# First cross attention of a four-layer block: the softmax denominators summed on Pool instead of by a matmul per key tile

## The diff under test

Pool adds up the tiles' probabilities of a batch element by element into a buffer `p_sum`, eleven additions per batch, each once the exponents of its tile are there. TensorE multiplies this sum by the ones once per batch, in the third slot of the next batch (`SUM_AT`), into a bank of the ring, and VectorE takes the reciprocal straight from that bank, one slot later than before. The exponents also wait until Pool has read the buffer that they overwrite, and ScalarE copies only the products out of PSUM.

```diff
--- before.py
+++ after.py
@@ -872,7 +872,7 @@
     ROWS = PARTS + 16
     P_BUFS, BUFS = 3, 3
     S_BANK, U_BANK, KV_BANK, RING_BANK = 0, 4, 5, 6
-    MAX_SLOTS, Y_AT = 10, 10
+    MAX_SLOTS, Y_AT, SUM_AT = 10, 10, 2
     CHUNKS = [(hp, m) for hp in range(H // 2) for m in range(NCH)]
 
     def max_at(k):
@@ -905,6 +905,8 @@
                     take(("turn", n + 1))
             if n >= 2 and n % 2 == 0 and k == Y_AT:
                 take(("y", n // 2 - 1))
+            if n >= 1 and k == SUM_AT:
+                take(("sum", n - 1))
 
     def bank_of(key):
         return KV_BANK if key in kv else RING_BANK + ring[key] % 2
@@ -963,7 +965,8 @@
         row_max = sb("row_max", [TP, H // 2])
         max_hi = sb("max_hi", [TP, H // 2], F32R)
         max_parts = sb("max_parts", [TP, H])
-        us = sb("us", [D, 2, QG])
+        p_sum = [sb(f"p_sum{j}", [KT, HQ]) for j in range(2)]
+        us = sb("us", [D, QG])
         inverse = sb("inverse", [D, QG])
         u_norm = sb("u_norm", [D, GH, TP])
         y_bias = sb("y_bias", [TP, D])
@@ -1023,6 +1026,11 @@
             def moved(eng, n):
                 eng.wait_ge(sg[f"moved_{n % BUFS}"], 6 * GR * DMA * (n // BUFS + 1))
 
+            def adds_before(s):
+
+                n, k = divmod(s - 1, NT)
+                return (NT - 1) * n + max(k, 1)
+
             @block.tensor
             def _(pe):
                 def prepare():
@@ -1097,13 +1105,17 @@
                         if n:
                             pe.wait_ge(sg["u_read"], n)
                     for g in range(GR):
-                        pe.matmul(ps[32 * g:32 * (g + 1), U_BANK, 0:QG], v[n % 2][:, k, 32 * g:32 * (g + 1)],
-                                  p[s % P_BUFS][:, g * QG:(g + 1) * QG], start=(k == 0), stop=(k == NT - 1))
+                        last = pe.matmul(ps[32 * g:32 * (g + 1), U_BANK, 0:QG], v[n % 2][:, k, 32 * g:32 * (g + 1)],
+                                         p[s % P_BUFS][:, g * QG:(g + 1) * QG], start=(k == 0), stop=(k == NT - 1))
+                    last.then_inc(sg["applied"], 1)
+
+                def add_up(n):
+                    pe.wait_ge(sg["summed"], (NT - 1) * (n + 1))
+                    pe_takes(pe, ("sum", n))
                     for g in range(GR):
-                        last = pe.matmul(ps[32 * g:32 * (g + 1), U_BANK, QG:2 * QG], c.ones[0:KT, 0:32],
-                                         p[s % P_BUFS][:, g * QG:(g + 1) * QG], start=False, stop=(k == NT - 1),
-                                         skip_group_check=True)
-                    last.then_inc(sg["applied"], 1)
+                        last = pe.matmul(ps[32 * g:32 * (g + 1), bank_of(("sum", n)), 0:QG], c.ones[0:KT, 0:32],
+                                         p_sum[n % 2][:, g * QG:(g + 1) * QG], start=True, stop=True)
+                    filled(last, ("sum", n))
 
                 def project(t):
                     pe.wait_ge(sg["u_made"], 2 * t + 2)
@@ -1128,6 +1140,8 @@
                             turn(n + 1)
                     if n >= 2 and n % 2 == 0 and k == Y_AT:
                         project(n // 2 - 1)
+                    if n >= 1 and k == SUM_AT:
+                        add_up(n - 1)
                     if 0 <= s - 1 < B * NT:
                         apply(s - 1)
 
@@ -1150,6 +1164,7 @@
                     act.wait_ge(sg["scored"], s + 1)
                     if s >= P_BUFS:
                         act.wait_ge(sg["applied"], s - P_BUFS + 1)
+                        act.wait_ge(sg["summed"], adds_before(s - P_BUFS + 1))
                     bank = S_BANK + 2 * (s % 2)
                     act.activation(two(p[s % P_BUFS][:]), halves(ps[0:KT, bank:bank + 2, :]), ACT.Exp,
                                    scale=scale).then_inc(sg["exp_done"], 1)
@@ -1173,7 +1188,7 @@
                     act.wait_ge(sg["applied"], NT * (n + 1))
                     if n:
                         act.wait_ge(sg["u_made"], n)
-                    act.activation(us[:], ps[:, U_BANK, 0:2 * QG].rearrange("p (i c) -> p i c", i=2), ACT.Copy).then_inc(sg["u_read"], 1)
+                    act.activation(us[:], ps[:, U_BANK, 0:QG], ACT.Copy).then_inc(sg["u_read"], 1)
 
                 def run(n, k):
                     if k == 1 and n >= 1:
@@ -1192,6 +1207,22 @@
             def _(pool):
                 for j in range(BUFS):
                     pool.memset(keys[j][PARTS:ROWS, :, :].bitcast(F32), 1.0).then_inc(sg["ones_made"], 1)
+                for n in range(B):
+                    total = p_sum[n % 2]
+                    for k in range(1, NT):
+                        s = n * NT + k
+                        pool.wait_ge(sg["exp_done"], s + 1)
+                        if k == 1:
+                            pool.wait_ge(sg["ones_made"], BUFS)
+                            if n:
+                                pool.wait_ge(sg["summed"], (NT - 1) * n)
+                            if n >= 2:
+                                wait_filled(pool, ("sum", n - 2))
+                            first = p[(s - 1) % P_BUFS]
+                        else:
+                            pool.wait_ge(sg["summed"], (NT - 1) * n + k - 1)
+                            first = total
+                        pool.tensor_tensor(total[:], first[:], p[s % P_BUFS][:], ALU.add).then_inc(sg["summed"], 1)
 
             @block.vector
             def _(dve):
@@ -1240,15 +1271,16 @@
                         negsel[:].rearrange("p (g a) c -> p g a c", a=2), ALU.mult), key)
 
                 def normalise(n):
-                    dve.wait_ge(sg["u_read"], n + 1)
+                    wait_filled(dve, ("sum", n))
                     if n:
                         dve.wait_ge(sg["u_made"], n)
-                    dve.reciprocal(inverse[:], us[:, 1, :]).then_inc(sg["inverted"], 1)
-                    dve.wait_ge(sg["inverted"], n + 1)
+                    was_read(dve.reciprocal(inverse[:], ps[:, bank_of(("sum", n)), 0:QG]), ("sum", n))
+                    wait_read(dve, ("sum", n))
+                    dve.wait_ge(sg["u_read"], n + 1)
                     if n >= 2 and n % 2 == 0:
                         wait_read(dve, ("y", n // 2 - 1))
                     dve.tensor_tensor(u_norm[:, :, (n % 2) * S:(n % 2 + 1) * S],
-                                      us[:, 0, :].rearrange("p (f q) -> p f q", q=S),
+                                      us[:].rearrange("p (f q) -> p f q", q=S),
                                       inverse[:].rearrange("p (f q) -> p f q", q=S), ALU.mult).then_inc(sg["u_made"], 1)
 
                 def add_y(t):
@@ -1286,7 +1318,7 @@
                             gather_max(n + 1)
                         if k == NT - 1:
                             finish_max(n + 1)
-                    if n >= 1 and k == 1:
+                    if n >= 1 and k == SUM_AT:
                         normalise(n - 1)
                     if n >= 2 and n % 2 == 0 and k == Y_AT:
                         add_y(n // 2 - 1)
```

## What the kernel has to compute

```python
Q = (query @ Wq + bq).reshape(b, sq, H, HD).transpose(0, 2, 1, 3)
KV = (key_value @ Wkv + bkv).reshape(b, sk, 2, H, HD)
K = KV[:, :, 0].transpose(0, 2, 1, 3)
V = KV[:, :, 1].transpose(0, 2, 1, 3)
scores = jnp.einsum('bhqd,bhkd->bhqk', Q, K) * scale
attn = jax.nn.softmax(scores, axis=-1)
out = jnp.einsum('bhqk,bhkd->bhqd', attn, V)
out = out.transpose(0, 2, 1, 3).reshape(b, sq, D)
return out @ Wo + bo
...
x = x + _L0_xattn_ref(_layernorm(x, axis=-1), ctx_1024, ...)
```

## Where the time went without the edit

| | |
|---|---|
| time before | 3555.4 us, median of 3 (3551.06 to 3555.67) |
| profiled execution: time, span | 3547.1 us, 3545.3 us |
| busy over the span | TensorE 82%, VectorE 62%, ScalarE 50%, Pool 22% |
| ones matmuls (L1103), first and last start | 95.0 us and 633.3 us |
| busy from 288 to 352 us, of 64 us | TensorE 58.2, VectorE 39.4, ScalarE 28.0, Pool 0.0 us; granted clock 1.00 |

### Profiler output for the unedited kernel

How to read it: one execution, slowest core, us unless ns; L and a number is a source line. 1 busy time by engine, 2 the same in 40 slices (tenths; PEclk the granted TensorE clock), 3 DMA queues, 4 the chain that set the end, 5 groups by cost and what they waited for, 6 DMA issues and landing times. The chain is left out here.

```text
span 3545.3 us, 54013 instructions
## 1 busy us (share of the span) xinstructions
PE 2916.5 (82%) x18577; PEld 2316.2 (65%) x18577; DVE 2196.0 (62%) x5899; ACT 1760.8 (50%) x3732; POOL 768.1 (22%) x567
## 2 busy tenths in 40 slices
PE   4898899588688559999999984395799999998366
PEld 2455555366466449999999973174688887877266
DVE  4556565453463418888888863511788888886664
ACT  1344444232132148888888751032677777775036
POOL 1000000110020012111111000000766666663052
PEclk9999999778777779999999996597899999999678
DMA  3343432003102331000110000025211111110076
GB/s 96 88 106 93 112 87 52 6 2 91 32 1 77 76 115 39 22 23 30 30 30 26 11 7 12 12 63 153 72 61 57 58 61 48 61 54 15 10 184 156
DMA packets 151500, 206.71 MB, mean 58 GB/s; under 512 B 17915, under 2 KB 119204, under 8 KB 150732
## 3 DMA queue, kind: packets, MB, share of 16 engines
q1 hardware_dynamic: 143052, 173.92, 17.5%
q0 software_dynamic: 8192, 29.48, 3.2%
HBM read 144.93 MB, written 16.06 MB: 45 GB/s over the span
## 5 line engine op out<-in xcount | busy, mean ns | idle before, releaser
L737 POOL TENSOR_TENSOR sb_p<-sb_side_rows,sb_mask_rows 112x500 f32<-112x500 f32 x384 | 507.1, 1359 | 738.9 <-DMA sb_mask_rows<-mask 559.7
L770 DVE TENSOR_TENSOR sb_pt_lo<-ps,sb_pt_hi 125x448 fp32r<-125x448 f32 x800 | 495.8, 620 | 243.3 <-ACT sb_pt_hi L679 241.6
L685 ACT ACTIVATE sb_p<-sb_p,sb_less_max 112x500 f32<-112x500 f32 (+1 forms) x768 | 548.2, 714 | 74.1 <-DVE sb_less_max L789 74.0
L679 ACT ACTIVATE sb_pt_hi<-ps 125x448 fp32r<-125x448 f32 x800 | 433.7, 542 | 281.6 <-PE ps L546 279.4
L546 PEld LDWEIGHTS ps<-sb_ident,sb_p 112*125 112x125 f32 x3200 | 461.2, 188 | 94.2 <-issue 50.6
L546 PE MATMUL ps<-sb_ident,sb_p 112*125 112x112 f32 x3200 | 474.5, 270 | 29.7 <-DVE sb_pt_lo L770 27.2
L534 PE MATMUL ps<-sb_ct_hi,sb_q_hi 128*112 128x500 f32 (+2 forms) x896 | 382.7, 427 | 32.9 <-DVE sb_ct_lo L757 18.6
L1218 DVE TENSOR_REDUCE sb_part_max<-ps 112x1 f32<-112x500 f32 x384 | 244.9, 674 | 201.5 <-PE ps L1081 199.6
L535 PE MATMUL ps<-sb_ct_hi,sb_q_lo 128*112 128x500 f32 (+2 forms) x896 | 325.7, 364 | 0.0
L536 PE MATMUL ps<-sb_ct_lo,sb_q_hi 128*112 128x500 f32 (+2 forms) x896 | 325.3, 363 | 0.0
L1154 ACT ACTIVATE sb_p<-ps 125x896 f32<-125x896 f32 x192 | 176.1, 917 | 265.0 <-PE ps L1056 264.5
(11 more groups left out here) (315 smaller groups left out, 5215.2 us busy)
## 6 DMA issues: line engine op xcount, KB each, us to landing
sb_keys<-sb_k_high SPq DMA_DIRECT2D x128, 187.5 KB, 3.8
qk<-sb_qk_a SPq DMA_DIRECT2D x8, 1792.0 KB, 6.6
sb_q_lo<-qk SPq DMA_DIRECT2D x32, 448.0 KB, 3.3
sb_w<-f_w SPq DMA_DIRECT2D x48, 256.0 KB, 3.6
sb_ct<-ctxT SPq DMA_DIRECT2D x16, 750.0 KB, 4.4
sb_keys<-sb_k_low SPq DMA_DIRECT2D x64, 187.5 KB, 4.0
sb_context<-ctx SPq DMA_DIRECT2D x16, 750.0 KB
sb_rows_in<-ctx SPq DMA_DIRECT2D x16, 750.0 KB
```

The source lines that it names most:

```text
L679: act.activation(pt_hi[b][:], ps[0:KT, TURN_BANK + s % 2, 0:QW], ACT.Copy).then_inc(sg["pt_high"], 1)
L685: act.activation(p[u][:, k0:k1], p[u][:, k0:k1], ACT.Exp, bias=less_max[:, u:u + 1], accum_out=part_sum[:, g % 2, r, j:j + 1]).then_inc(sg ...
L737: pool.tensor_tensor(p[slot_of(g, r)][:, k0:k1], side_rows[:, hp, k0:k1], mask_rows[:, k0:k1], ALU.add).then_inc(sg["biased"], 1)
L770: dve.tensor_tensor(pt_lo[b][:], ps[0:KT, TURN_BANK + s % 2, 0:QW], pt_hi[b][:].bitcast(F32), ALU.subtract).then_inc(sg["pt_low"], 1)
```

## Forecast, written ahead of the run

The prediction took TensorE to pace the first cross attention slot by slot; 4.9 us saved a batch less 0.45, 0.8 and 0.7 left 2.9 us, 47 us over 16 batches, giving 3510 us, between 3484 and 3550.

## Measured

New time over old: 1.0111, so slower.

The changed kernel takes 3588.4 us (median of 4, 3584.28 to 3597.86) against 3553.2 us before (median of 4); the ratio is 1.0111, with a 95% interval of 1.0076 to 1.0146. It is slower, and outside the range that was forecast.

What follows compares the result with a forecast made beforehand.

Steps and rivals of the forecast that it cites:

- a gain of 47 us: First cross attention: 2.9 us saved in each batch, over 16 batches.
- some 31 us for a batch: Forecast length of a batch after the change, against which Pool's additions, at most 27 us a batch, were compared.
- The matmuls of the row sums and the reciprocal: Costs per batch: four row-sum matmuls, 0.45 us with the turn; 1.54 us reciprocal holding a ring bank, 0.7 us more waiting.
- The 0.41 us a slot: TensorE, each of twelve slots: scores directly follow the values' matmuls, saving about 0.41 us, 4.9 us a batch.
- The places where it would not come through: Batch-end wait for VectorE's queries (1.08 us), third maximum after the keys' low part (0.41 us becomes wait), reciprocal's bank (0.7 us).
- The sum of 2.9 us a batch: Net gain per batch on TensorE: 4.9 - 0.45 - 0.8 - 0.7 = 2.9 us.
- the way to the other side: Pool's adds take 3.2 us with hand-over, eleven make 35 us and pace the batch; about 3575 us; slower overall had 0.09.

## Looking back

### Why the prediction was wrong

The forecast was 3510 us, by a gain of 47 us, and the kernel took 3588.4 us against 3553.2 us before.

**The main cause: TensorE did not set the pace in more than half of a batch.** The forecast said that TensorE runs its slots one after another with hardly a gap, so that 0.41 us less work in each would shorten the batch. From the sixth slot of a batch to the first slot of the next, the pace is that of 24 small transfers on one queue, which bring the keys and queries of the batch after the next. From their first issue to the first maximum that needs them it takes 19.2 to 20.8 us in both kernels. The kernel before already waited for them in 12 batches, 16.0 us in all. After the change these slots are shorter and the transfers are not: the wait rose to 49.9 us in 15 batches. With the query transfers issued ahead of the keys the wait was gone in both kernels, and then the change was worth what its mechanism says: 3481.3 us with it and 3517.0 us without it. The trace before had a second sign of this. The forecast took some 31 us for a batch after the change, so about 34 us before it; the batches before took 35.1 us on average, and anything from 32.7 to 38.1 us.

**The second half of the cause: the wait also took the clock.** Before, the stage ran at a granted clock of 0.97 of 2.4 GHz; after, at 0.85. In the turn of a batch that began at 477 us of the trace after, TensorE ran at 1.2 GHz behind a wait of 2.45 us, and for some slots the values' matmuls took 0.98 us instead of 0.59 us. Six useless matmuls put into the wait brought the clock back to 0.97 and the kernel to 3553.3 us, 35 us faster with more work. The page "TensorE: Matmul & The Clock Gate" of the Trainium skill tells of the same, in its section "HAM oscillation — how this bites in real kernels": in the kernel described there, a wait for a DMA of about 3 to 5 us in every turn of a loop makes TensorE start the next turn at the half clock. This trace agrees, with a clock of 0.50 from 496.5 to 506 us, right behind a wait, and here already behind one of 2.45 us.

**The account of a period.** Between the finishes of the queries, which VectorE makes once per batch, it took 35.1 us before and 37.1 us after; with the query transfers first, 33.1 and 30.7 us. So the waits for transfers and what followed them cost 35.1 - 33.1 = 2.0 us before and 37.1 - 30.7 = 6.4 us after. Of these 6.4 us the clock is at least 2.5 us (37.1 less the 34.6 us with six matmuls in the wait, where it still fell in five of 14 turns) and the transfers are the rest, at most 3.9 us. The change gains 2.4 us where nothing waits and pays 4.4 us more for the waits: 2.0 us a period, 28 us in 14.

The two parts of a turn show it too, on average of 14 turns. From the first issue of the transfers to the first maximum it took 20.0 us before and 19.6 us after. From there to the next first issue it took 15.1 us before, 17.5 us after and 15.0 us with the six matmuls. In the turns in which TensorE kept 2.4 GHz through this second part, it took 14.3 us before and 14.2 us with the six matmuls; after the change alone there was no such turn. So the transfers held the first part, and the second got no shorter even at the full clock. The matmuls of the row sums and the reciprocal, which the forecast had listed as costs, lie in this part; how they use up what its five slots save, some 2 us, was not tested. The loss is the lower clock in this part: 17.5 us against 15.1 us.

**What held.** The 0.41 us a slot came as 0.39 us: from the values' matmuls to the next scores it went from 0.90 to 0.51 us. The places where it would not come through: TensorE still waits 0.66 us for the queries at the end of a batch, and up to 0.81 us for the reciprocal that now holds a bank of the ring. The sum of 2.9 us a batch was measured as 2.4 us once the transfers were out of the way. Pool's addition takes 2.11 us, where at most 2.4 us had been forecast, and in the periods with maxima and transfers Pool is off the path: with additions of 8 columns instead of 896 the period was 37.5 us, against 37.1 us, and with the query transfers first it was 30.7 us with the whole additions.

**What was left out: the last batch.** The forecast compared Pool's eleven additions with an average batch of 31 us. In the last batch there are no keys, maxima or transfers to prepare, and a slot of TensorE took 1.5 us before the change. There ten additions of 2.2 us run back to back for 22.1 us and set the end: 34.2 us from the last finish of the queries to the next stage, against 25.2 us before and 20.9 us with additions of 8 columns. With the query transfers first, the last batch cost the same: 34.2 us with the change and 25.3 us without it. That is the way to the other side that the forecast named, Pool pacing the batch through the buffers, but in one batch of 16 and for 9 us. That the 3575 us named for it are near the measured time is luck: they asked for additions of 3.2 us in every batch.

### What to carry to other kernels

Before work is taken from the busiest engine, look for waits on transfers in its own timeline, however short: a chain of a fixed length that already ends last once per turn takes the gain of all slots that lie beside it. Such a wait costs twice where it lets TensorE's clock fall, so the first thing to shorten is the chain, here by issuing what does not depend on late data first. And a helper engine that fits the mean turn must also fit the shortest one, in the drain of the pipeline.

### What the runs showed of the hardware

Six matmuls per batch that nobody reads, put into TensorE's wait for the transfers, made the changed kernel 35 us faster (3588.4 to 3553.3 us).

A conversion on VectorE that has nothing to do with Pool's data got nearly eight times as long beside Pool's additions. Its row in the kernel before, after, and with Pool's additions cut to 8 of 896 columns (duration, least, median and most, in ns):

```profile
L1226 DVE CAST sb_max_hi<-sb_row_max x16: 170/171/173, 82.7 to 609.6; 112x8 fp32r<-112x8 f32 x16
```

```profile
L1257 DVE CAST sb_max_hi<-sb_row_max x16: 171/1304/1400, 79.8 to 637.3; 112x8 fp32r<-112x8 f32 x16
```

```profile
L1260 DVE CAST sb_max_hi<-sb_row_max x16: 171/172/174, 83.5 to 642.2; 112x8 fp32r<-112x8 f32 x16
```

With 8 columns in Pool's additions it is back at 172 ns. The Trainium skill, in "SBUF — State Buffer", section "Who interferes with whom", says that a cast on VectorE can need the port pair that it shares with GpSimd, and that the later one blocks until the earlier has finished. The trace agrees: in all 15 batches with a long conversion, it ended 0.02 to 0.03 us after the addition that was running when it began, for example at 489.90 us behind an addition that ended at 489.88 us. In the last batch a product of two SBUF operands on VectorE got longer beside an addition too, 2.03 us instead of 0.39 us:

```profile
646.69 2.03 DVE L1282 TENSOR_TENSOR sb_u_norm<-sb_us,sb_inverse 128x224 f32<-128x224 f32 x1
```

The reductions of the maxima kept their 674 ns, and with the conversion back at 172 ns the period was no shorter (37.5 against 37.1 us).

In one turn of a batch (476.95 to 495.21 us of the trace after), the 24 transfers between buffers on the chip cost 18.3 us of issue on one queue, about 0.76 us each; the first maximum followed 1.3 us after the last issue had ended.
